# A two-layer mixture-of-experts kernel: the first and last pass of the pair loop reordered on TensorE and VectorE

### What is the reference?

```python
# layer 0
c = x @ W0.T + b0 + (x @ A0[label0[b]]) @ B0.T * 0.5
logits = c @ route_w.T
gate = one_hot(argmax(logits)) * max(logits)
x = x + sum_e gate[e] * (c @ A_e.T) @ Bw_e.T
# layer 1
c = x @ W1 + (x @ A1[label1[b]]) @ B1[label1[b]]
probs = softmax(c @ W_router.T)
p, i = top_k(probs, 2); combine = one_hot(i) * p / sum(p)
x = x + c @ W_base.T + b_base + 2 * sum_e combine[e] * (c @ A_e.T) @ B_e.T
```

### What was edited?

No operation is added or dropped. Three lists change.

- TensorE, first pass: the base matmuls of side 0 go ahead of the turn of gated1, half of the base matmuls of side 1 and the adapter product of side 1 go ahead of the turns of gated0, and ffn1 follows these.
- VectorE, first pass: the low part of u of side 1 is made ahead of the two routings of layer 0 instead of behind them.
- Last pair: the routing is split into a ranking and a gating. VectorE makes the low part of u of side 1 between ranking and gating of side 0, then the y sum of the pair before, then ranks side 1, and only then makes the low part of gated1 of side 0. TensorE applies the adapter to the side of side 1 before the last base chunk of side 0, and turns the last gated tile ahead of the second half of the base matmuls of side 1.

```diff
--- before.py
+++ after.py
@@ -586,15 +586,29 @@
                 adapt0(q, 0)
                 adapt0(q, 1)
                 side1(p, 1, range(KC) if p > 0 else range(KC - 1, KC))
-                turn_gated1(p, 0)
-                base1(p, 0, late if p > 0 else range(KC))
-                turn_u1(p, 1)
-                turn_gated0(q, 0)
-                turn_gated0(q, 1)
-                adapt_base1(p, 0)
-                ffn1(p, 0)
-                adapt_side1(p, 1)
-                if q < PAIRS - 1:
+                if p > 0:
+                    turn_gated1(p, 0)
+                    base1(p, 0, late)
+                    turn_u1(p, 1)
+                    turn_gated0(q, 0)
+                    turn_gated0(q, 1)
+                    adapt_base1(p, 0)
+                    ffn1(p, 0)
+                    adapt_side1(p, 1)
+                else:
+                    base1(p, 0, range(KC))
+                    turn_gated1(p, 0)
+                    turn_u1(p, 1)
+                    adapt_base1(p, 0)
+                    base1(p, 1, early)
+                    adapt_side1(p, 1)
+                    turn_gated0(q, 0)
+                    turn_gated0(q, 1)
+                    ffn1(p, 0)
+                if p == 0:
+                    ffn0(q)
+                    base1(p, 1, late)
+                elif q < PAIRS - 1:
                     base1(p, 1, early)
                     ffn0(q)
                     base1(p, 1, late)
@@ -614,15 +628,16 @@
             side1(p, 1, late)
             base1(p, 0, early)
             turn_u1(p, 1)
-            base1(p, 0, late)
+            base1(p, 0, range(KC // 2, KC - 1))
+            adapt_side1(p, 1)
+            base1(p, 0, range(KC - 1, KC))
             adapt_base1(p, 0)
             turn_gated1(p, 0)
-            adapt_side1(p, 1)
             base1(p, 1, early)
             ffn1(p, 0)
+            turn_gated1(p, 1)
             base1(p, 1, late)
             adapt_base1(p, 1)
-            turn_gated1(p, 1)
             ffn1(p, 1)
 
 
@@ -826,7 +841,7 @@
                 at = U1_AT[side]
                 low(u1[:, side, :, U1 - 1], acc_of(2 * p + side)[:, at:at + R1], u1[:, side, :, 0]).then_inc(u1_low, 1)
 
-            def route1(p, side):
+            def rank1(p, side):
                 t = 2 * p + side
                 at = SIDE_AT[side]
                 scores = acc_of(2 * p + side)[:, at + ER:at + SIDE]
@@ -838,6 +853,9 @@
                 finished(dve.scalar_tensor_tensor(out=chosen[:, side, :], in0=expert_no[:, :], scalar=top1_at[:, side, 1:2],
                                                   in1=first[:, side, :], op0=ALU.is_equal, op1=ALU.add))
 
+            def gate1(p, side):
+                t = 2 * p + side
+                at = SIDE_AT[side]
                 dve.wait_ge(expo_ready, t + 1)
                 finished(dve.scalar_tensor_tensor(out=weight[:, side, :], in0=chosen[:, side, :], scalar=1.0,
                                                   in1=expo[:, side, :], op0=ALU.mult, op1=ALU.mult,
@@ -848,6 +866,10 @@
                                          scalar=inverse[:, side:side + 1],
                                          in1=weight[:, side, :].unsqueeze(2).to_broadcast([P, E, RE]),
                                          op0=ALU.mult, op1=ALU.mult).then_inc(gated1_ready, 1)
+
+            def route1(p, side):
+                rank1(p, side)
+                gate1(p, side)
 
             def low_gated1(p, side):
                 dve.wait_ge(gated1t_high, 2 * p + side + 1)
@@ -921,9 +943,14 @@
                     low_gated1(p - 1, 1)
                     sum_y(p - 1, 1)
                 route1(p, 0)
-                route0(q, 0)
-                route0(q, 1)
-                low_u1(p, 1)
+                if p == 0:
+                    low_u1(p, 1)
+                    route0(q, 0)
+                    route0(q, 1)
+                else:
+                    route0(q, 0)
+                    route0(q, 1)
+                    low_u1(p, 1)
                 low_gated1(p, 0)
                 low_gated0(q, 0)
                 low_gated0(q, 1)
@@ -936,14 +963,17 @@
             p = PAIRS - 1
             low_u1(p, 0)
             low_gated1(p - 1, 1)
-            route1(p, 0)
+            rank1(p, 0)
             low_u1(p, 1)
+            gate1(p, 0)
+            sum_y(p - 1, 1)
+            rank1(p, 1)
             low_gated1(p, 0)
-            route1(p, 1)
-            sum_y(p - 1, 1)
+            gate1(p, 1)
             low_gated1(p, 1)
             sum_y(p, 0)
             sum_y(p, 1)
+
 
 
 # ---- launch: one core; inputs and the output as the reference has them ----
```

### Where does the old version spend its time?

One profiled execution on the slowest core, in us unless ns is written; L12 is line 12 of the kernel. 1 busy time (PEld: TensorE's weight loads), 2 busy tenths in 40 slices (PEclk: granted clock), 3 DMA queues, 4 the chain that ended last, 5 costly groups with the idle time before them and its releaser, 6 DMA issues.

```text
span 94.3 us, 1676 instructions
## 1 busy us (share of the span) xinstructions
PE 85.3 (90%) x572; PEld 80.8 (86%) x572; DVE 55.0 (58%) x194; ACT 32.8 (35%) x93; POOL 23.1 (24%) x47
## 2 busy tenths in 40 slices
PE   0199999999999999998999999999999999997950
PEld 0175999999999999996899999999999999997830
DVE  0041999142284953148669558669648689642880
ACT  5163978437215721322224140405230414222010
POOL 7993001999550013504000200400200200000000
PEclk9999999999999999999999999999999999999995
DMA  3999999823610089900005603020002020000036
GB/s 32 354 341 356 395 399 345 244 89 88 150 40 0 0 256 230 158 7 7 0 0 116 217 0 112 6 111 0 0 0 111 7 94 17 0 0 3 0 122 211
DMA packets 7018, 10.90 MB, mean 116 GB/s; under 512 B 738, under 2 KB 4322, under 8 KB 7010
## 3 DMA queue, kind: packets, MB, share of 16 engines
q1 hardware_dynamic: 7010, 10.80, 36.7%
HBM read 7.70 MB, written 2.10 MB: 104 GB/s over the span
## 4 chain that ended last, share of the span: by engine, by line
PE 81%; DVE 9%; DMA 4%; issue 1%; ACT 1%; DVEq 0%
PE acc L358 46%; PE layer L439 10%; PE acc L412 5%; PE layer L358 4%; DMA cat_w_n<-in_cat_w_dram 4%; PE bank_x_u L358 3%; PE layer L391 3%; PE layer L350 2%; PE bank_x_u L350 2%; PE layer L449 1%; PE acc L503 1%; DVE gated L846 1%; PE bank_x_u L399 1%; PE bank_gated L350 1%; PE bank_gated L391 1%
## 5 line engine op out<-in xcount | busy, mean ns | idle before, releaser
L358 PE MATMUL acc<-m_b,x_t 128*128 128x408 f32 x84 | 17.9, 356 | 0.0
L358 PEld LDWEIGHTS acc<-m_b,x_t 128*128 128x128 f32 x84 | 15.1, 188 | 0.0
L358 PE MATMUL acc<-cat_w_s 128*128 128x256 f32 (+1 forms) x84 | 14.6, 330 | 0.0
L358 PEld LDWEIGHTS acc<-cat_w_s 128*128 128x128 f32 x84 | 13.3, 201 | 0.6 <-issue 0.6
L358 PE MATMUL acc<-m_a,x_t 128*128 128x256 f32 x84 | 12.3, 285 | 0.0
L358 PEld LDWEIGHTS acc<-m_a,x_t 128*128 128x128 f32 x84 | 11.2, 191 | 0.1
L767 DVE TENSOR_TENSOR cat_w_s<-cat_w_n,cat_w_s 128x512 fp32r<-128x512 f32 (+3 forms) x8 | 5.8, 761 | 8.2 <-ACT cat_w_s L635 8.0
L439 PE MATMUL layer<-m,x_t 128*128 128x168 f32 x64 | 10.3, 306 | 0.0
L305 POOL CAST m_b<-lora_g 128x64 fp32r<-128x64 f32 x8 | 1.9, 236 | 30.9 <-PE acc L358 30.9
L439 PEld LDWEIGHTS layer<-m,x_t 128*128 128x128 f32 x64 | 9.4, 189 | 0.0
L412 PE MATMUL acc<-cat_w_n 128*128 128x256 f32 (+1 forms) x8 | 4.7, 768 | 4.3 <-DMA cat_w_n<-in_cat_w_dram 4.3
(11 more groups left out here) (101 smaller groups left out, 144.4 us busy)
## 6 DMA issues: line engine op xcount, KB each, us to landing
x_t<-in_x_turned_dram SPq DMA_DIRECT2D x4, 512.0 KB, 4.0
cat_w_n<-in_cat_w_dram SPq DMA_DIRECT2D x4, 452.0 KB, 5.2
out_dram<-y SPq DMA_DIRECT2D x7, 256.0 KB, 2.0
w_cat_n<-in_w_cat_dram SPq DMA_DIRECT2D x4, 340.5 KB, 8.2
g_stack<-g SPq DMA_DIRECT2D x3, 196.0 KB, 4.6
cat_w_n<-in_cat_w_dram SPq DMA_DIRECT2D x1, 512.0 KB, 9.5
lora_a_g<-in_lora_a_dram SPq DMA_DIRECT2D x8, 64.0 KB, 2.1
exp_b_n<-in_exp_b_dram SPq DMA_DIRECT2D x1, 512.0 KB, 8.5
```

The source lines that it names most:

```text
L358: last = pe.matmul(dst, left[a], right[b], start=start and n == 0, stop=stop and n == 2, skip_group_check=True)
```

### How long did it take before?

| what | value |
|---|---|
| time, median of 3 runs | 95.81 us (95.46 to 95.97) |
| profiled execution, its own time | 96.31 us |
| its span | 94.3 us, granted TensorE clock 0.988 |
| PE busy | 85.3 us (90%), 572 instructions |
| PE weight loads busy | 80.8 us (86%) |
| DVE (VectorE) busy | 55.0 us (58%), 194 instructions |
| ACT (ScalarE) busy | 32.8 us (35%), 93 instructions |
| POOL (GpSimd) busy | 23.1 us (24%), 47 instructions |
| chain that ended last, by engine | PE 81%, DVE 9%, DMA 4%, issue 1%, ACT 1% |

### What happened to the run time?

Run time went down by 1.4%.

| what | before | after |
|---|---|---|
| time, median of 6 runs | 95.92 us (95.46 to 96.0) | 94.55 us (94.22 to 94.87) |
| ratio after / before | | 0.9862, 95% interval 0.9836 to 0.9889 |
| profiled execution, its own time | 96.31 us | 94.67 us |
| its span | 94.3 us | 92.5 us |
| PE busy | 85.3 us (90%) | 85.0 us (92%) |

The account below looks back on a forecast made before the run. TensorE was taken to set the pace where the change acts, with VectorE's last ranking and gating, then turn, copy, subtraction and y sums, setting the end. 95.8 - 0.7 - 0.75 = 94.4 us, range 93.8 to 95.2.

Parts of the forecast that it names:

- a gain of 0.7 us in the first pass: First pass: TensorE's two stops on VectorE (0.42 and 0.21 us) go, and ffn0 starts at 46.3 instead of 47.3; net 0.7 us.
- 0.75 us in the last pair: Last pair: turn, copy, subtraction and three y sums follow the last gated tile at their old lengths; the end gains 0.75 us.
- a new wait of about 0.25 us ahead of ffn0: First pass: gated tiles come later in TensorE's order, leaving ffn0 a new wait of about 0.25 us.
- both stops need both lists: First pass: twelve base matmuls (about 1.4 us) fill the first stop; u's subtraction ahead of two routings removes the second.
- The passes between carry the gain on: Passes between first pass and last pair: bound by TensorE, they carry on the net 0.7 us.
- u's turn 0.6 us earlier: Last pair: u is subtracted at about 84.9 under base matmuls, so its turn comes 0.6 us earlier, at 85.05.
- The last gated tile 0.8 us earlier: Last pair: VectorE's chain after u has the last gated tile ready at 88.6 instead of 89.4.
- the 2.87 of the sum: Last pair, VectorE after gating to 85.7: y sum 0.69, ranking 1.12, low part of gated1 0.29, gating 0.77 us.
- New waits of TensorE for the low part (0.4 us) and for the last tile (0.3 us): Last pair: TensorE waits 0.4 us for gated1's low part and 0.3 us for the last gated tile, under VectorE's chain.

### Why was the prediction right, and which terms were off?

The forecast was 94.4 us (range 93.8 to 95.2), added up from a gain of 0.7 us in the first pass and of 0.75 us in the last pair. Measured were 94.55 us; the two gains came as 0.73 and 0.56 us.

- **The main cause.** TensorE, which sets the pace, no longer stops twice for VectorE in the first pass (0.42 us for a gated tile, the result of a routing, 0.21 us for the adapter's u; its busy time in that pass fell by another 0.17 us), and in the last pair the last gated tile is ready earlier and is turned (transposed by TensorE) at once. The first pass shrank from 12.92 to 12.19 us and the last pair from 12.81 to 12.25. With the first pass changed alone these were 12.19 and 12.80 us, with the last pair changed alone 12.94 and 12.24: two separate gains of 0.73 and 0.56 us, each shown by itself.
- **First pass: a gain of 0.7 us, less a new wait of about 0.25 us ahead of ffn0, the expert matmuls of layer 0.** It came as 0.73 us. The new wait idled the weight loads for 0.28 us, but the matmuls for only 0.07 us; the first six matmuls of ffn0 then took 0.98 us, where they took 0.87 before. The forecast that both stops need both lists held: with TensorE's new order alone (VectorE's u left behind the two routings) the wait for u grew to 0.86 us and the pass took 13.29 us, 0.37 more than before; with the early u alone TensorE stopped 0.42 us for the gated tile again and the pass took 12.71.
- **The passes between carry the gain on.** They took 29.16 us before and 29.21 after. That the change lost 0.05 us there is not shown: with the first pass left as before and only the last pair changed they took 29.20.
- **Last pair: u's turn 0.6 us earlier. This term was mis-sized.** Counted from the first matmul of the last pair it came 0.23 us earlier (6.80 to 6.57 us). TensorE still waited 0.25 us for it (0.48 before), where the forecast hid the subtraction under base matmuls. The forecast let VectorE subtract u as soon as ScalarE had copied it. The trace shows 0.67 us of idle VectorE behind the ranking, ending 0.48 us after ScalarE's copy; before, the pause at the same place of its list, ahead of the gating, was 0.23 us. With the gating put back ahead of u (no split) the turn was at 6.80 us again and the last pair 0.22 us longer, so the split earned 0.22 us and not the several tenths that an immediate subtraction would have given.
- **The last gated tile 0.8 us earlier, the end 0.75 us.** The tile came 0.66 us earlier (10.52 to 9.86 us into the last pair) and the end 0.56. That the tile lost so little on the forecast is partly luck: with u late, the gating behind it ended 7.18 us into the last pair, 0.34 us later than added up, but the four pieces of VectorE that follow (a y sum, a ranking, a low part, a gating) took 2.68 us and not the 2.87 of the sum. They overlap in the trace: the y sum began at 84.76 us, when the gating ahead of it ended at 84.85. Of the 0.1 us lost behind the tile, 0.08 lies between the last two starts on VectorE: the halves of the last y sum began 0.67 us after the y sum ahead of them, before 0.59. In the changed kernel TensorE runs six base matmuls and an adapter matmul between the turn and ffn1, the expert matmuls of layer 1; with the turn alone put back behind them, the distance was 0.59 again (88.95 to 89.54). That this is a wait for ffn1's first half fits these rows but was not tried by itself.
- **New waits of TensorE for the low part (0.4 us) and for the last tile (0.3 us).** They were 0.21 us and none that the trace shows: its matmuls came later than added up, and the waits lie under VectorE's chain as forecast.
- **What the forecast did not say** is how much of the end hangs on the place of the last turn. With that one call back behind the base matmuls, the tile was ready as early as in the changed kernel, lay for 0.80 us, and the last pair took 12.82 us: the whole gain of the end was gone.

### What carries over to other kernels?

When one engine sets the pace and another feeds it in both directions, a new order pays in full only if both lists move: put ready work of the pacing engine ahead of the wait, and move what it waits for next ahead of the feeder's long runs. Moving one alone can cost more than it gives (TensorE's list alone lost 0.37 us here, VectorE's alone gave 0.21, both gave 0.73). And at the end of a kernel, place the consumer of the last result where it can take it at once: here the earlier result gained nothing when it met a later reader (12.82 us for the last pair, as before).

### What did the runs show that was not expected?

VectorE paused behind the first ranking of the last pair with nothing that the trace shows to wait for. With the gating next, the pause was 0.23 us (kernel before, and the kernel whose routing wasn't split); with u's subtraction next, 0.67 us, of which 0.19 went by until ScalarE had copied u. In the first pass of the changed kernel the same subtraction followed ScalarE's copy by 0.04 us (42.54 to 42.58). The 0.67 us repeats in every kernel that has the subtraction there, also with only the last pair changed, so it goes with the place in the list and not with a single run.

On the DMA side, the moved rate in 40 slices of 78 to 86 us of the changed kernel, and the instruction queue in it:

```profile
GB/s 0 0 0 0 0 0 0 0 0 0 0 0 0 0 0 0 0 0 0 0 0 0 0 0 0 0 0 0 0 0 0 0 0 41 0 0 0 0 0 0
...
q14 instruction: 1, 0.01, 0.3%
```

The only instruction packet between 78 and 86 us of the changed kernel, 0.01 MB, moved at about 84.7 us, 0.7 us behind the end of the pause; in the kernel before one moved at about 85.6, 0.9 us behind the end of its pause (84.75). The Trainium skill, "Runtime: NRT & Kernel Launch", section "Instruction fetch mechanics", says that an engine's instruction store is refilled in blocks of 16 KiB, and calls the cost of crossing a block "mostly hidden". Such a crossing would fit the place of the pause; if it is one, about 0.2 us of it was not hidden before and up to 0.48 us after. Two things speak against it: the packet carried about 8 KB (an estimate, 41 GB/s over a slice of 0.2 us), half of such a block, and came behind the pause; and a crossing at one place of the list does not by itself say why the pause is 0.23 us with the gating next and 0.67 us with the subtraction. No run moved the place of the pause, so the cause stays open.
